# An adaptive layer and a mixture of experts on Trainium2: block 1's data ahead of chunk 1's weights, and its modulation inside chunk 0

## The chip, the cores and the metric

The kernel runs on one core of a Trainium2 chip. The metric is the device time of one launch in microseconds (us); lower is better. The engines are named as in the profile: PE is TensorE's matmul (PEld its weight load), DVE VectorE, ACT ScalarE, POOL GpSimd, SP SyncE, which here only issues transfers.

## The reference

x is 64 batches of 32 tokens of 128 features. Two layers are applied, each added to its input. Cut to what matters:

```python
# layer 0: modulated, demodulated linear map
ys = cond * (1 / sqrt(128))                       # 64 x 128, one row per batch
d = rsqrt((ys * ys) @ (weight * weight) + 1e-8)
x1 = x + ((x * ys[:, None, :]) @ weight) * d[:, None, :]
# layer 1: two shared experts of 256 and eight routed ones of 128
shared = sum(silu(x1 @ w1[e].T) * (x1 @ w3[e].T) @ w2[e].T for e in range(2)) / 2
s = sigmoid(concat(x1, cond per token) @ W_router.T)
gates = top-2 of (s + router_bias), s of the two over their sum
routed = sum(gelu(x1 @ r1[e].T) @ r2[e].T * gates[:, e] for e in range(8))
out = x1 + (shared + routed) / 4
```

## The kernel before

Features lie on the 128 partitions and the 2048 tokens along the free axis, in four blocks of 512 (NB = 4). The first block is worked in two halves of 256. All data is float32. A product of activations with weights is made of three passes in the format fp32r: each operand is split into a high part (a rounding copy on ACT, L271) and a low part (a subtraction on POOL, L511, or DVE, L355), and high by high, high by low and low by high are summed in PSUM. Products that must be float32 in one go (the modulation, L602 and L587; the demodulation, L598) show in the trace as two passes each.

Opening. SP issues the input transfers in a written order (L237 to L248): the condition, x's two halves of block 0, the weights of shared chunk 1 (L240), x's block 1 (L241), the weights of chunks 2 and 3 (L242), and so on. ACT issues the modulation weight and chunk 0's weights (L267, L268). DVE zeroes a tile (L357), and TensorE multiplies zeros ten times (WARM_BEFORE, L595). DVE squares the condition and the weight (L359 to L362), TensorE multiplies the squares (L598) and goes on with seven zero products (WARM_BETWEEN, L599, all in L592). ACT takes the root (L277), then runs a Silu on one element so that Silu's table is loaded early (L278). DVE makes the reciprocal (L364) and after it x times ys for the two halves (L368); TensorE multiplies both by the modulation weight (L602). DVE scales the product by the reciprocal (`rescale`, L375) and adds x (`residual`, L380): that is x1.

Shared chunks. `shared_up(n)` for n = 0 to 15 (block n // 4, chunk n % 4) makes two products from x1; ACT applies Silu to the first (L301), DVE multiplies by the second (L457, the hidden tile), ACT and POOL or DVE split it, and TensorE's `shared_down` follows SKEW = 5 chunks later. Chunk 0 is written by halves (L624 to L636): four products high and low weight by x_hi, then two by x_lo. ACT's copies of weights (`up_high`) stand between its other work: chunk 0's weights at L286, chunk 1's between x_hi of half 0 and x_hi of half 1 (L291), chunks 2 and 3 behind chunk 0's Silu (L303).

The modulation of block n + 1 follows chunk n, for n = 0 to 2 (L699 to L705): POOL has made x times ys for the block (`modulate`, L522), TensorE multiplies (L587), and DVE rescales and adds behind chunk n's hidden tile (L458 to L460). Every engine runs its instructions in the written order; semaphores join the engines, one wait each where the listing shows `wait_ge`. POOL's order is: the clearing of three tables, chunk 0's low weights, block 1's multiply, chunk 1's low weights (which wait for both x_lo halves), the multiplies of blocks 2 and 3, the low weights of chunks 2 and 3.

After that come the router (logits, a chain of small DVE operations spread over chunks 7 to 11, gates through DRAM to all partitions) and 32 routed experts' steps, each one product up, Gelu, gate and one product down, and the output.

Of the kernel before, what the change touches and what calls it, by code (L numbers as in the profile page):

```python
# [23 lines left out]
F32 = mybir.dt.float32  # L24
F32R = mybir.dt.float32r
ALU = mybir.AluOpType
ACT = mybir.ActivationFunctionType
AX_X = mybir.AxisListType.X

C = 128  # L30
BATCH = 64
# [3 lines left out]
NB = N // BLK  # L35
BPB = BLK // SEQ
# [14 lines left out]
XSCALE = float(C) ** -0.5  # L51
FAR = -3.0e38
WARM_BEFORE = 10
WARM_BETWEEN = 7

GATES_AFTER = 12
LOGITS_AFTER = {3: (0, 1), 4: (2,), 5: (3,)}
# [26 lines left out]
def build(nc, x_halves, x_blocks, cond_rows_in, w0, w_up_pairs, w_up_shared, w_up_routed, w_down_shared, w_down_routed, small_rows, out_blocks):  # L84
    gate_dram = nc.dram_tensor("gate_dram", (NB * E, BLK), F32, kind="Internal").ap()
    with ExitStack() as ctx:
# [122 lines left out]
        def tok(b):  # L209
            return bass.ds(b * BLK, BLK)  # L210

        def in_dram(pieces, i):

            return pieces[i * C:(i + 1) * C, :]
# [6 lines left out]
        def half(h):  # L221
            return bass.ds(h * HALF, HALF)
# [4 lines left out]
        def batches(t, at, n):  # L227

            return t[:, at:at + n].unsqueeze(2).broadcast_to([t.shape[0], n, SEQ])
# [5 lines left out]
        @block.sync  # L235
        def _(sp):
            sp.dma_start(cond_router[:], cond_rows_in).then_inc(in_cond, 16)  # L237
            for h in range(2):
                sp.dma_start(x[:, half(h)], in_dram(x_halves, h)).then_inc(in_x0[h], 16)
            sp.dma_start(up_w[:, 2 * C:4 * C], in_dram(w_up_pairs, 1)).then_inc(in_up_s[1], 16)  # L240
            sp.dma_start(x[:, tok(1)], in_dram(x_blocks, 0)).then_inc(in_x[1], 16)  # L241
            sp.dma_start(up_w[:, 4 * C:SH], w_up_shared).then_inc(in_up_s[2], 16)  # L242
            sp.dma_start(small[:], small_rows).then_inc(in_small, 16)
            for b in range(2, NB):
                sp.dma_start(x[:, tok(b)], in_dram(x_blocks, b - 1)).then_inc(in_x[b], 16)
            sp.dma_start(down_w[:, 0:SD], w_down_shared).then_inc(in_down_s, 16)
            sp.dma_start(up_w[:, SH:], w_up_routed).then_inc(in_up_r, 16)
            sp.dma_start(down_w[:, SD:], w_down_routed).then_inc(in_down_r, 16)  # L248
            sp.wait_ge(gate_rows_done, 1)
            sp.dma_start(gate_dram, gate_rows[:]).then_inc(gate_stored, 16)  # L250
            sp.wait_ge(gate_stored, 16)
            for m in range(NB * E):
                if m >= GRING:
                    sp.wait_ge(hidden_done, NS + m - GRING + 1)
                sp.dma_start(gate_wide[:, m % GRING, :], gate_dram[m:m + 1, :].broadcast_to([128, BLK])).then_inc(
                    gate_wide_in[m % GRING], 16)
            for b in range(NB - 1):
                sp.wait_ge(acc_taken, NB + b + 1)
                sp.dma_start(in_dram(out_blocks, b), result[:, tok(b)]).then_inc(out_done, 16)
            sp.wait_ge(acc_taken, 2 * NB)  # L260
            sp.dma_start(in_dram(out_blocks, NB - 1)[:, half(0)], result[:, last_half(0)]).then_inc(out_done, 16)
            sp.wait_ge(out_done, 16 * (NB + 1))
# [3 lines left out]
        def _(act):  # L266
# [8 lines left out]
            nc.scalar.activation(table[:, 0:1], eps[0:1, :], ACT.Sqrt)  # L275
            act.wait_ge(demod_mm, 1)
            nc.scalar.activation(demod_root[:], demod_ps, ACT.Sqrt, bias=eps[:]).then_inc(demod_root_done, 1)  # L277
            nc.scalar.activation(table[:, 1:2], eps[0:1, :], ACT.Silu)  # L278

            def up_high(piece, at, count):  # L280

# [68 lines left out]
        def _(dve):  # L350
# [3 lines left out]
            def sub(out, a, b):  # L354
                return nc.vector.tensor_tensor(out, a, b, ALU.subtract)  # L355

            nc.vector.memset(zeros.bitcast(F32), 0.0).then_inc(zeros_ready, 1)  # L357
            dve.wait_ge(in_cond, 16)
            nc.vector.scalar_tensor_tensor(ys_sq[:], cond, 1.0 / C, cond, ALU.mult, ALU.mult).then_inc(squares_ready, 1)  # L359
            nc.vector.tensor_scalar(ys[:], cond, XSCALE, None, ALU.mult).then_inc(ys_ready, 1)  # L360
            dve.wait_ge(in_mod_w, 16)
            mult(mod_sq[:], mod_w[:], mod_w[:]).then_inc(squares_ready, 1)  # L362
            dve.wait_ge(demod_root_done, 1)
            nc.vector.reciprocal(demod[:], demod_root[:]).then_inc(demod_ready, 1)  # L364
            dve.wait_ge(ys_ready, 1)
            for h in range(2):
                dve.wait_ge(in_x0[h], 16)
                mult(by_batch(xy[:, half(h)]), by_batch(x[:, half(h)]),  # L368
                     batches(ys, h * BPB // 2, BPB // 2)).then_inc(xy_dve, 1)
            dve.wait_ge(demod_ready, 1)  # L370

            def rescale(part, mod, first_batch, count):
# [14 lines left out]
                sub(x1_lo[:, half(h)], x1[:, half(h)], x1_hi[:, half(h)]).then_inc(x1_lo_dve, 1)  # L387
            dve.wait_ge(cond_rows_mm, 1)
            nc.vector.tensor_copy(cond_rows[:], cond_rows_ps).then_inc(cond_rows_done, 1)

            def wide(ap):
                return ap.unsqueeze(2).broadcast_to([128, TILES, E])
# [52 lines left out]
            for n in range(NS):  # L445
                gates_first, gates_later, gates_last = GATE_PLAN.get(n, (0, 0, 0))
                if n == TURN_AFTER:
                    dve.wait_ge(logit_mm, 1)
                    dve.wait_ge(cond_rows_done, 1)
                    nc.vector.tensor_tensor(by_batch(logit[:]), by_batch(logit_rows_ps[0:2 * NB * E, :]),  # L450
                                            batches(cond_rows, 0, BPB), ALU.add).then_inc(logit_done, 1)
                if n == TURN_AFTER + 1:
                    dve.wait_ge(score_done, 1)
                gate_step(gates_first)
                dve.wait_ge(act_done, n + 1)
                dve.wait_ge(mul_ready, n + 1)
                mult(hidden[:, n % RING, :], activated[:, n % ARING, :], up_ps[:, 2 * (n % 2) + 1, :]).then_inc(hidden_done, 1)  # L457
                if n + 1 < NB:  # L458
                    rescale(tok(n + 1), mod_ps[n + 1], (n + 1) * BPB, n + 3)
                    residual(tok(n + 1), mod_ps[n + 1], n + 3)  # L460
                gate_step(gates_later)
                for m in LOW_AFTER.get(n, ()):
                    low(m % RING, m)
                if n == TURN_AFTER:
                    dve.wait_ge(logit_turned, 1)
                    dve.wait_ge(low_logit_done, 1)
                    nc.vector.tensor_tensor(by_block(full_logit[:]).rearrange("p b t e -> p t b e"),
                                            logit_ps[:, :, 0, :].rearrange("p t (b e) -> p t b e", e=E),
                                            low_logit[:].rearrange("p t (b e) -> p t b e", e=E), ALU.add).then_inc(full_logit_done, 1)
                gate_step(gates_last)  # L470
                if n >= CH + SKEW and (n - SKEW) % CH == 0:
                    take_shared((n - SKEW) // CH - 1)
# [36 lines left out]
        def _(pool):  # L509
            def sub(out, full, upper):  # L510
                return nc.gpsimd.tensor_tensor(out, full, upper, ALU.subtract)  # L511

            nc.gpsimd.memset(eps[:], EPS).then_inc(eps_ready, 1)
            nc.gpsimd.memset(router_cond[:], 0.0).then_inc(router_zero, 1)
            nc.gpsimd.memset(router_hi[:].bitcast(F32), 0.0)
# [62 lines left out]
        def _(pe):  # L578
# [17 lines left out]

            pe.wait_ge(squares_ready, 2)
            nc.tensor.matmul(demod_ps, mod_sq[:], ys_sq[:], start=True, stop=True).then_inc(demod_mm, 1)  # L598
            keep_busy(WARM_BETWEEN)  # L599
            for h in range(2):  # L600
                pe.wait_ge(xy_dve, h + 1)
                nc.tensor.matmul(mod_half_ps[h], mod_w[:], xy[:, half(h)], start=True, stop=True).then_inc(mod_mm, 1)  # L602
# [7 lines left out]
            def shared_up(n):  # L610
# [11 lines left out]
                if n == 0:  # L622
                    pe.wait_ge(up_hi_s, 1)
                    for h in range(2):  # L624
                        outs = [up_ps[:, k, half(h)] for k in range(2)]
                        pe.wait_ge(x1_hi_done, h + 1)
                        for out, weights in zip(outs, (w1, w3)):
                            nc.tensor.matmul(out, up_hi[:, weights], x1_hi[:, half(h)], start=True, stop=False)
                        pe.wait_ge(up_lo_s, 1)
                        for out, weights in zip(outs, (w1, w3)):  # L630
                            nc.tensor.matmul(out, up_lo[:, weights], x1_hi[:, half(h)], start=False, stop=False)
                        pe.wait_ge(x1_lo_dve, h + 1)
                        for out, weights, ready in zip(outs, (w1, w3), (pre_ready, mul_ready)):
                            last = nc.tensor.matmul(out, up_hi[:, weights], x1_lo[:, half(h)], start=False, stop=True)
                            if h == 1:
                                last.then_inc(ready, 1)  # L636
                    return
# [58 lines left out]

            for n in range(NS):
                shared_up(n)
                if n + 1 < NB:  # L699
                    pe.wait_ge(xy_pool, n + 1)  # L700
                    if n + 1 == 2:
                        pe.wait_ge(x1_done, 2)
                    if n + 1 == 3:
                        pe.wait_ge(cond_rows_done, 1)
                    modulated(n + 1)  # L705
                if n >= SKEW:
                    shared_down(n - SKEW)
                for b in LOGITS_AFTER.get(n, ()):
                    logits(b)
                if n == TURN_AFTER:  # L710
                    turn_logits()
                if n == GATES_AFTER:
                    turn_gates()
# [109 lines left out]
```

## Time and profile before

| | |
|---|---|
| median of 3 runs | 96.66 us (96.28 to 96.76) |
| profiled execution, its own time | 96.4 us |
| its span, first to last instruction | 93.9 us |
| PE busy | 89.4 us (95%), 419 instructions |
| DVE busy | 72.3 us (77%), 129 instructions |
| ACT busy | 67.5 us (72%), 120 instructions |
| POOL busy | 43.7 us (47%), 47 instructions |

The span is what one profiled execution took from its first to its last instruction; the times of the runs are longer by what lies around it. Matmuls are pipelined: one that shows 0.42 us can be followed by the next after 0.21. Times of rows are in us from the start of the span. A row's parts are: start, duration, engine, line, operation, output<-inputs, sizes, count, and in brackets the idle time of the engine before it and what ended it. The chain of waits is the work followed back from the last instruction, at each step to what released it. The queue of an engine that issues transfers is marked with a q (SPq).

### The profile page before, as it was taken

What the parts mean: (1) busy time and instruction counts of PE and PEld (TensorE: products, weight loads), DVE (VectorE), ACT (ScalarE), POOL (GpSimd) and SP (SyncE); (2) the same over time, 40 slices, a digit from 0 to 9 for tenths busy, and PEclk for the clock granted to TensorE, in tenths of its full rate; (3) what the DMA queues carried; (4) which work ended last, traced back from release to release, by engine and by line L of the source; (5) the groups of instructions that cost most, each with busy time, mean ns of one, the idle gap of its engine ahead of it and who ended that gap; (6) DMA issues with size and microseconds to landing.
All of it is one profiled execution on the core that took longest, in us unless ns stands there. A gap on an engine that the chain in (4) does not pass through costs nothing.

```text
span 93.9 us, 1336 instructions
## 1 busy us (share of the span) xinstructions
PE 89.4 (95%) x419; PEld 73.0 (78%) x419; DVE 72.3 (77%) x129; ACT 67.5 (72%) x120; POOL 43.7 (47%) x47
## 2 busy tenths in 40 slices
PE   4997999999999999999999999999999999999980
PEld 4986666888788877888888888888888888888970
DVE  1377699999639999974699969699696996789740
ACT  2664679796798649749978887787787788779600
POOL 3136999925007999784131541505505235225500
PEclk9999999999999999999999999999999999999999
DMA  2979900000000000139996866667566665600203
GB/s 45 221 256 366 381 37 0 0 0 7 0 0 0 3 0 0 31 126 332 318 295 138 214 215 187 198 193 194 195 186 194 189 200 188 249 0 0 112 0 112
DMA packets 7397, 12.64 MB, mean 135 GB/s; under 512 B 960, under 2 KB 1984, under 8 KB 7392
## 3 DMA queue, kind: packets, MB, share of 16 engines
q1 hardware_dynamic: 6960, 12.24, 42.0%
q10 hardware_dynamic: 432, 0.33, 1.1%
q8 instruction: 3, 0.05, 0.2%
q14 instruction: 2, 0.02, 0.1%
HBM read 11.45 MB, written 1.11 MB: 134 GB/s over the span
## 4 chain that ended last, share of the span: by engine, by line
PE 93%; DVE 3%; issue 0%; DVEq 0%
PE up_ps L580 13%; PE up_ps L584 12%; PE up_ps L581 12%; PE acc_ps L584 10%; PE acc_ps L581 10%; PE acc_ps L580 10%; PE acc_ps L592 4%; PE misc_ps L584 3%; PE misc_ps L580 3%; PE misc_ps L581 3%; PE acc_ps L757 2%; PE acc_ps L761 2%; PE acc_ps L758 2%; PE misc_ps L587 2%; PE misc_ps L675 1%; PE misc_ps L676 1%
## 5 line engine op out<-in xcount | busy, mean ns | idle before, releaser
L511 POOL TENSOR_TENSOR hid_lo<-hidden,hid_hi 128x512 fp32r<-128x512 f32 x20 | 25.9, 1298 | 38.9 <-ACT hid_hi L271 38.9
L580 PE MATMUL up_ps<-x_hi,up_hi 128*128 128x512 f32 x50 | 21.1, 423 | 0.0
L584 PE MATMUL up_ps<-x_hi,up_lo 128*128 128x512 f32 x50 | 19.8, 397 | 0.0
L581 PE MATMUL up_ps<-x_lo,up_hi 128*128 128x512 f32 x50 | 19.6, 392 | 0.0
L271 ACT ACTIVATE hid_hi<-hidden 128x512 fp32r<-128x512 f32 x28 | 17.5, 624 | 2.5 <-DVE hidden L352 2.5
L584 PE MATMUL acc_ps<-hid_hi,down_lo 128*128 128x512 f32 x40 | 15.8, 394 | 0.0
L581 PE MATMUL acc_ps<-hid_lo,down_hi 128*128 128x512 f32 x40 | 15.7, 392 | 0.0
L580 PE MATMUL acc_ps<-hid_hi,down_hi 128*128 128x512 f32 x40 | 15.6, 390 | 0.0
L339 ACT ACTIVATE up_ps<-up_ps 128x512 f32<-128x512 f32 x20 | 11.6, 582 | 5.5 <-PE up_ps L584 5.5
L352 DVE TENSOR_TENSOR hidden<-activated,up_ps 128x512 f32<-128x512 f32 x16 | 10.9, 681 | 3.6 <-ACT activated L301 2.3
L301 ACT ACTIVATE activated<-up_ps 128x512 f32<-128x512 f32 x16 | 9.5, 593 | 5.5 <-PE up_ps L584 4.0
L352 DVE TENSOR_TENSOR up_ps<-up_ps,gate_wide 128x512 f32<-128x512 f32 x13 | 9.1, 699 | 3.5 <-ACT up_ps L339 2.7
L580 PEld LDWEIGHTS up_ps<-x_hi,up_hi 128*128 128x128 f32 x50 | 9.4, 188 | 2.9 <-issue 0.7
L581 PEld LDWEIGHTS up_ps<-x_lo,up_hi 128*128 128x128 f32 x50 | 9.4, 188 | 2.7 <-issue 0.7
L584 PEld LDWEIGHTS up_ps<-x_hi,up_lo 128*128 128x128 f32 x50 | 9.4, 188 | 2.2
L581 PEld LDWEIGHTS acc_ps<-hid_lo,down_hi 128*128 128x128 f32 x40 | 7.5, 188 | 1.9
L355 DVE TENSOR_TENSOR hid_lo<-up_ps,hid_hi 128x512 fp32r<-128x512 f32 x13 | 8.9, 681 | 0.0
L580 PEld LDWEIGHTS acc_ps<-hid_hi,down_hi 128*128 128x128 f32 x40 | 7.5, 188 | 1.6
L584 PEld LDWEIGHTS acc_ps<-hid_hi,down_lo 128*128 128x128 f32 x40 | 7.5, 188 | 1.6
L355 DVE TENSOR_TENSOR hid_lo<-hidden,hid_hi 128x512 fp32r<-128x512 f32 x8 | 8.7, 1096 | 0.0
L339 ACT ACTIVATE misc_ps<-misc_ps 128x512 f32<-128x512 f32 x12 | 7.0, 582 | 2.3 <-PE misc_ps L584 2.3
L271 ACT ACTIVATE hid_hi<-up_ps 128x512 fp32r<-128x512 f32 x13 | 7.7, 593 | 0.0
(112 smaller groups left out, 148.9 us busy)
## 6 DMA issues: line engine op xcount, KB each, us to landing
gate_wide<-gate_dram SPq DMA_DIRECT2D x32, 256.0 KB, 3.7
x<-x_blocks SPq DMA_DIRECT2D x3, 256.0 KB, 4.5
out_blocks<-xy SPq DMA_DIRECT2D x3, 256.0 KB, 3.4
up_w<-w_up_routed SPq DMA_DIRECT2D x1, 512.0 KB, 6.1
down_w<-w_down_routed SPq DMA_DIRECT2D x1, 512.0 KB, 6.8
x<-x_halves SPq DMA_DIRECT2D x2, 128.0 KB, 2.6
up_w<-w_up_shared SPq DMA_DIRECT2D x1, 256.0 KB, 4.6
down_w<-w_down_shared SPq DMA_DIRECT2D x1, 256.0 KB, 5.2
```

Source lines behind the costliest of these rows:

```text
L271: return nc.scalar.activation(out, in_, ACT.Copy)
L301: nc.scalar.activation(activated[:, n % ARING, :], up_ps[:, 2 * (n % 2), :], ACT.Silu).then_inc(act_done, 1)
L339: nc.scalar.activation(routed_ps[m % 6], routed_ps[m % 6], ACT.Gelu).then_inc(act_done, 1)
L352: return nc.vector.tensor_tensor(out, a, b, ALU.mult)
L355: return nc.vector.tensor_tensor(out, a, b, ALU.subtract)
L511: return nc.gpsimd.tensor_tensor(out, full, upper, ALU.subtract)
L580: nc.tensor.matmul(out, w_hi, v_hi, start=first, stop=False)
L581: nc.tensor.matmul(out, w_hi, v_lo, start=False, stop=False)
L584: return nc.tensor.matmul(out, w_lo, v_hi, start=False, stop=last)
L587: nc.tensor.matmul(mod_ps[b], mod_w[:], xy[:, tok(b)], start=True, stop=True).then_inc(mod_mm, 1)
L592: nc.tensor.matmul(acc_ps[:, 1, 0:HALF], zeros[:, 0:128], zeros, start=True, stop=True)
L757: nc.tensor.matmul(last_ps[h], down_hi[:, weights], upper, start=e == 0, stop=False)
```

## The change

In SP's queue x's block 1 is issued ahead of the weights of chunk 1. ACT's one-element Silu is gone. DVE no longer writes the zeros; POOL does, as its first instruction. DVE makes both multiplies of block 0 ahead of the reciprocal, and the rescale and residual of block 1 ahead of chunk 0's hidden tile. TensorE makes one zero product of 64 columns in float32 in place of seven of 256 in fp32r, and block 1's modulation inside chunk 0: behind half 0's four products with x_hi, ahead of its products with x_lo. What is computed stays the same.

```diff
-WARM_BETWEEN = 7
+WARM_BETWEEN = 1
...
             for h in range(2):
                 sp.dma_start(x[:, half(h)], in_dram(x_halves, h)).then_inc(in_x0[h], 16)
+            sp.dma_start(x[:, tok(1)], in_dram(x_blocks, 0)).then_inc(in_x[1], 16)
             sp.dma_start(up_w[:, 2 * C:4 * C], in_dram(w_up_pairs, 1)).then_inc(in_up_s[1], 16)
-            sp.dma_start(x[:, tok(1)], in_dram(x_blocks, 0)).then_inc(in_x[1], 16)
...
             nc.scalar.activation(demod_root[:], demod_ps, ACT.Sqrt, bias=eps[:]).then_inc(demod_root_done, 1)
-            nc.scalar.activation(table[:, 1:2], eps[0:1, :], ACT.Silu)
...
-            nc.vector.memset(zeros.bitcast(F32), 0.0).then_inc(zeros_ready, 1)
...
-            dve.wait_ge(demod_root_done, 1)
-            nc.vector.reciprocal(demod[:], demod_root[:]).then_inc(demod_ready, 1)
             dve.wait_ge(ys_ready, 1)
             for h in range(2):
                 dve.wait_ge(in_x0[h], 16)
                 mult(by_batch(xy[:, half(h)]), by_batch(x[:, half(h)]),
                      batches(ys, h * BPB // 2, BPB // 2)).then_inc(xy_dve, 1)
+            dve.wait_ge(demod_root_done, 1)
+            nc.vector.reciprocal(demod[:], demod_root[:]).then_inc(demod_ready, 1)
...
             nc.vector.tensor_copy(cond_rows[:], cond_rows_ps).then_inc(cond_rows_done, 1)
+            rescale(tok(1), mod_ps[1], BPB, 3)
+            residual(tok(1), mod_ps[1], 3)
...
-                if n + 1 < NB:
+                if 0 < n < NB - 1:
                     rescale(tok(n + 1), mod_ps[n + 1], (n + 1) * BPB, n + 3)
                     residual(tok(n + 1), mod_ps[n + 1], n + 3)
...
+            nc.gpsimd.memset(zeros.bitcast(F32), 0.0).then_inc(zeros_ready, 1)
             nc.gpsimd.memset(eps[:], EPS).then_inc(eps_ready, 1)
...
-            keep_busy(WARM_BETWEEN)
+            for _ in range(WARM_BETWEEN):
+                nc.tensor.matmul(acc_ps[:, 1, 0:BATCH], zeros[:, 0:C].bitcast(F32), zeros[:, 0:BATCH].bitcast(F32),
+                                 start=True, stop=True)
...
                         for out, weights in zip(outs, (w1, w3)):
                             nc.tensor.matmul(out, up_lo[:, weights], x1_hi[:, half(h)], start=False, stop=False)
+                        if h == 0:
+                            pe.wait_ge(xy_pool, 1)
+                            modulated(1)
                         pe.wait_ge(x1_lo_dve, h + 1)
...
-                if n + 1 < NB:
+                if 0 < n < NB - 1:
                     pe.wait_ge(xy_pool, n + 1)
```

## Rows read from the trace of the kernel before

**Rows 1.** The chain that ended last, its shares by engine (the page)
```profile
PE 93%; DVE 3%; issue 0%; DVEq 0%
```

**Rows 2.** Busy times by stretch; length, busy (instructions), granted clock, DMA share, GB/s
```profile
core 0: us, PE busy (x) PEld busy (x) DVE busy (x) ACT busy (x) POOL busy (x), PEclk, DMA share, GB/s
...
16.50:24.00 7.50, 7.50 (x34) 5.80 (x33) 7.45 (x10) 5.55 (x10) 4.09 (x3) 1.00 0.01 2
```

**Rows 3.** The chain in order of time, from 0 to 12 us; start, length
```profile
1.19 2.50 PE acc_ps L592 x10
3.69 0.32 PE up_ps L598 x2
4.01 1.60 PE acc_ps L592 x7
5.61 0.52 PE acc_ps L602 x2
...
9.24 0.23 PE up_ps L631 x2
...
9.70 0.86 PE acc_ps L587 x2
10.55 0.23 PE up_ps L580
```

**Rows 4.** Instructions in order of time, DVE, 4 to 11 us
```profile
4.39 0.55 DVE L364 RECIPROCAL demod<-demod_root 128x64 f32<-128x64 f32 x1 [1.20 <-ACT demod_root L277]
4.86 0.69 DVE L352 TENSOR_TENSOR xy<-x,ys 128x256 f32<-128x256 f32 x2
6.22 0.43 DVE L352 TENSOR_TENSOR acc_ps<-acc_ps,demod 128x256 f32<-128x256 f32 x1 [0.67 <-PE acc_ps L602]
...
7.83 0.99 DVE L355 TENSOR_TENSOR x_lo<-x,x_hi 128x256 fp32r<-128x256 f32 x2
...
10.25 0.69 DVE L352 TENSOR_TENSOR hidden<-activated,up_ps 128x512 f32<-128x512 f32 x1 [1.35 <-ACT activated L301]
```

**Rows 5.** The same view, ACT, 4 to 10 us
```profile
4.38 1.28 ACT L278 ACT_TABLE_LOAD   x1
...
7.47 0.40 ACT L271 ACTIVATE up_hi<-up_w 128x256 fp32r<-128x256 f32 x1
...
7.95 0.42 ACT L271 ACTIVATE x_hi<-x 128x256 fp32r<-128x256 f32 x1
...
9.62 0.60 ACT L301 ACTIVATE activated<-up_ps 128x512 f32<-128x512 f32 x1 [1.26 <-PE up_ps L634]
```

**Rows 6.** The same view, POOL, 7 to 13 us
```profile
7.11 1.05 POOL L524 TENSOR_TENSOR xy<-x,ys 128x512 f32<-128x512 f32 x1
...
8.96 0.74 POOL L511 TENSOR_TENSOR up_lo<-up_w,up_hi 128x256 fp32r<-128x256 f32 x1 [0.80 <-DVE x_lo L355]
...
11.68 1.44 POOL L511 TENSOR_TENSOR up_lo<-up_w,up_hi 128x256 fp32r<-128x256 f32 x2
```

**Rows 7.** SP's issues by time; issues by size and us to landing; L241's landing
```profile
1.18 0.90 SPq L239 DMA_DIRECT2D x<-x_halves  x2
...
2.12 0.43 SPq L240 DMA_DIRECT2D up_w<-w_up_pairs  x1
2.59 0.43 SPq L241 DMA_DIRECT2D x<-x_blocks  x1
...
x<-x_halves SPq DMA_DIRECT2D x2, 128.0 KB, 2.6
...
up_w<-w_up_pairs SPq DMA_DIRECT2D x1, 128.0 KB, 4.0
...
DMA to landing us min/median/max: 4.4/4.4/4.4
```

**Rows 8.** The first clearing of tiles by DVE and POOL, in order of time
```profile
0.86 0.27 DVE L357 MEMSET hid_lo<- 128x256 f32 x1 [0.86 <-PEq L817]
0.87 0.23 POOL L515 MEMSET router_hi<- 128x152 f32 x1
```

**Rows 9.** TensorE's first product of chunk 0 and its idle time before
```profile
7.71 0.48 PE L628 MATMUL up_ps<-x_hi,up_hi 128*128 128x256 f32 x2 [0.59 <-ACT x_hi L271]
```

## The prediction

> **What bounds the kernel now.** I read the chain of waits first, summed by engine: TensorE holds 93% of it [rows 1]. The busy times of a stretch in the middle say the same: TensorE is busy for all 7.50 us from 16.5 to 24 [rows 2]. From the moment the products of chunk 1 begin, the kernel ends a nearly fixed time later, so the change is worth what it moves that moment. Then the chain in order of time for the opening [rows 3]: TensorE's warming products (L592) end at 5.61, x's products with the modulation weight (L602) take 0.52, then DVE and ACT make x1, chunk 0's products run, block 1's modulation product (L587) takes 0.86 and chunk 1 starts at 10.55. By starts of instructions L587 begins at 9.54 (two passes) and chunk 1 follows 0.86 later, at 10.40. I work with this second clock: the number to beat is 10.40.
>
> **Edit 1, fewer warming products; x's multiply ahead of the reciprocal.** The halves of x are issued at 1.18 and 1.65 and land 2.6 later, at 3.75 and 4.3 [rows 7]. DVE multiplies them only at 4.86, because the reciprocal stands in front (4.39, 0.55, it waited 1.20 for ACT's root) [rows 4]. In the new order the multiplies (0.69 for both, which overlap; about 0.4 each) start at 3.77 and 4.34 and end at 4.15 and 4.75; the reciprocal runs from 4.75 to 5.30. On TensorE, L592's seven took 1.60, 0.23 each; one product of 64 columns in two passes replaces them, which I size by the demodulation product of the same shape, 0.32 [rows 3]. So TensorE is free at about 4.0 and takes half 0 at 4.3. But here it still runs slowly: an L592 product of 256 columns costs 0.23 and two of the same size in chunk 0 (L631) cost 0.23 together [rows 3]. That is a factor of two, and the clock's two levels are 1.2 and 2.4 GHz: the zero products ran at the lower. L587's two passes of 512 columns take 0.86 at the high level, so x's products, two passes of 256, cost 0.43 per half there and 0.86 at the low one. Half 0 ends near 5.35, half 1 near 6.05 if the clock rises about when it does now, 5.6. The rescale of half 0 starts 0.1 behind its product: 5.47 instead of 6.22 [rows 4], 0.75 earlier; the reciprocal (5.30) is in time. x1 of both halves comes 0.75 earlier with it: half 1, which ACT takes up at 7.95 now [rows 5], is ready at 7.2.
>
> **Edit 2, the explicit load of Silu's table.** It holds ACT from 4.38 for 1.28 [rows 5]. Without it the copy of chunk 0's weights runs at once, at about 4.35. The load does not vanish: Silu still needs its table, and the load goes in front of chunk 0's Silu, behind x_hi of half 1. Its cost on the path is bounded by nothing and 1.28. ACT idled 1.26 ahead of that Silu [rows 5]; in the new order x_hi of half 1 ends at about 7.75 and Silu is wanted near 9.7, so 1.28 fits with 0.6 to spare. I take nothing; the cover is this idle time, and if chunk 0 ended before 9.0 the load would show.
>
> **Edit 3, x's block 1 ahead of chunk 1's weights in SP's queue.** Both take one issue of 0.43; block 1 is issued at 2.12 instead of 2.59 and landed 4.4 after its issue, 6.99; the weights landed 4.0 after 2.12, at 6.1 [rows 7]. Later transfers keep their places. Block 1 can't land before 6.1, where half its bytes did from this place, nor, with fewer bytes ahead, later than 6.99. I take 6.55, its old landing less one issue interval, since the queue is the same. The weights then land where both were in before, near 7.0. Behind them on ACT stands x_hi of half 1: the copy of the weights (7.47 now, 0.40) goes to 7.0, and x_hi, at 7.95 now, starts at 7.33 although its x1 was ready at 7.2. DVE's x_lo of half 1 follows and ends near 8.2 (8.82 now: 0.99 for both from 7.83) [rows 4, 5]. Chunk 0's last products want it at 9.3: the wait is hidden by 1.1.
>
> **Edit 4, block 1's modulation inside chunk 0.** TensorE now waits there for POOL's xy of block 1, and every later product of chunk 0 is queued behind this wait. POOL started that multiply at 7.11, 0.12 after the landing, and took 1.05 [rows 6]. New: 6.67 to 7.72. (POOL's low parts of chunk 0's weights, 0.74 a piece, go ahead near 4.8: they want the copy of ACT and both multiplies of DVE.) Half 0's first products start at 7.71 now [rows 9] and 0.75 earlier in the new order, so the four with x_hi are done by about 7.5 and TensorE waits, about 0.3. L587 starts at 7.83, ends its passes at 8.69, and the remaining eight products of 256 columns (0.115 each, 0.92) end at 9.61. Chunk 1 follows at once, as no modulation stands between. Against 10.40 that is 0.79 earlier. This sum goes through POOL and the landing of block 1, no longer through DVE and the root.
>
> On DVE the rescale and residual of block 1 move ahead of chunk 0's hidden multiply: they wait for L587's end at 8.85 and take 0.69 each, to 10.35, in time of which DVE now idles 1.35 [rows 4]. Chunk 0's Silu ends at 10.3, so the hidden multiply (queued behind the residual) starts at 10.4 rather than 10.25; Chunk 1's six passes of 0.23 (its product at 10.55 begins them) and block 2's modulation of 0.86 put chunk 2 at 11.9, and TensorE wants the hidden tile only for its second half, near 12.6. POOL follows x_lo of half 1 (8.2) with chunk 1's low parts (0.74, to 9.0; wanted at 10.1), two multiplies of 1.05 for blocks 2 and 3 (to 11.1; the first wanted at 11.0, done at 10.1) and the low parts of chunks 2 and 3 (1.44 from 11.68 now) [rows 6], to 12.5; chunk 2's third pass wants the first of these at 12.4, and it is done at 11.8. So DVE and POOL keep up with the move of 0.8.
>
> **Edit 5, the zeros on POOL.** DVE wrote them in 0.27 from 0.86; POOL starts earlier, 0.74, and pays 0.23 for 152 columns [rows 8], so about 0.3. TensorE starts up to 0.1 earlier or later; the demodulation product waits for its weight anyway. The three memsets behind it slip 0.3 under ACT's table load and the transfers. Nothing.
>
> **Sum.** 0.79 off the span of 93.9, and off the profiled execution of 96.4 (2.5 lie around the span). The median of the runs, 96.66, stands 0.26 above the profiled one; I take the same step off it: 95.9. With block 1's landing at its ends the gain is 0.35 to 1.25: 95.4 to 96.3. This is the forecast, chance 0.66. What a measurement can tell from no change is about 0.5%, 0.48 us.
>
> **Rival, TensorE's clock rises late (slower).** Now TensorE goes from 1.19 to x's products without a break [rows 3], and the cheap products come only after that. The change opens holes: 0.3 at 4.0, about 0.4 ahead of chunk 0, 0.3 at 7.5. If these keep the low level, the modulation product costs 1.72 instead of 0.86 and the eight behind it 1.84 instead of 0.92 [rows 3], together 1.78 if the level holds through chunk 0: net 1.0 slower, 97.6. It decides from a rise after 10.3, where half of the time since 7.83 eats the gain of 0.79 and 0.48 more; a rise by 9.4 still leaves a gain or nothing. For it speaks that no row shows a rise across holes. Against it, the holes are small beside the work, and the level, once high, now stays so across 0.59 of idling ahead of L628 [rows 9]. Chance 0.13.
> The Trainium skill, TensorE: Matmul & The Clock Gate, "Why this matters for your kernels", asks that TensorE be kept busy continuously to reach the high level; read strictly it makes this rival the forecast, 97.6 against 95.9. The rows show only a run up without a hole, so they agree and do not test it.
>
> **Rival, the landing does not move (no change).** If block 1's transfer is limited by its own first packets and still lands at 6.99, chunk 1 starts at 10.05: gain 0.35, 96.3. That block 1 took 4.4 where x's halves took 2.6 [rows 7] speaks for something of its own. Chance 0.12.
>
> **Rival, the gain is given back later (no change).** DVE is busy 7.45 of 7.50 us between 16.5 and 24 [rows 2]; if its order, not TensorE's, sets the pace there, the early start is lost in waits for hidden multiplies. Against it, DVE's own work starts earlier by as much and TensorE shows no idle there. Left over: 0.1 to 0.3 gain, 96.5. Chance 0.09.
>
> **How the numbers follow.** Faster by over 0.5% (under 96.18): most of the forecast's 0.66, less the share of it with a late landing, plus a little of the rivals: 0.68. Slower (over 97.14): 0.12. Between: 0.20. The range is 95.2 to 96.9: the forecast's ends, the two rivals of no change, and a clock that rises somewhat late; the late clock through chunk 0 is left out.
>
> **What would show it.** In the profile after: L587's first product inside chunk 0 starting near 7.8, right behind POOL's xy; block 1 landing near 6.55; x's products at 4.3 and spaced 0.43; a table load between x_hi of half 1 and chunk 0's Silu that nobody waits for; chunk 1's first product near 9.6. Wrong would be: products of 256 columns spaced 0.21 after 7 us, POOL's xy still at 7.1, chunk 0's Silu waiting for its table, or new gaps on TensorE between 12 and 37 us.

## The result and the profile after

| | before | changed |
|---|---|---|
| all executions of the first measurement | 96.14 to 96.76 us, median 96.58 (6) | 95.08 to 97.97, median 97.34 (6) |
| ratio of executions near each kernel's fastest | | 0.9871 (95% interval 0.9832 to 0.9909) |
| profiled execution, its own time and span | 96.4, 93.9 us | 95.08, 92.9 us |

The ratio leaves out executions over 1.5% above a kernel's fastest, and of the changed kernel's six that was four, at 97.03 to 97.97; two were at 95.08 and 95.31. So the change makes the kernel 1.3% faster in some executions and 1% slower in others. A later measurement of the same kernel (r12 below) gave four of 14 at 95.15 to 95.77 and ten at 96.94 to 98.70. Over all 20, six lie under 95.8 and fourteen over 96.9, and the median is 97.10.

I call an execution of the changed kernel short (under 95.8) or long (over 96.9). The profiled execution was a short one. Its chain of waits in order of time (start, length), cut to what matters:

```profile
1.18 2.76 DMA x<-x_halves
...
4.04 0.80 DVE xy L351 x2
4.83 0.47 DVE demod L367
...
6.26 0.43 ACT x_hi L271
...
6.82 0.47 PE up_ps L631 x2
7.29 0.23 PE up_ps L634 x2
7.53 1.09 PE acc_ps L588 x2
8.62 0.24 PE up_ps L640 x2
...
9.32 0.23 PE up_ps L640 x2
9.54 0.23 PE up_ps L581
```

The zero products that stood in this chain before [rows 3] are gone; x's transfer, its multiply and the reciprocal stand there. Block 1's modulation (now L588) lies between the parts of chunk 0, and chunk 1 (L581) begins at 9.54 in the clock of the chain, where it was 10.55. By starts of instructions it is 9.38 against 10.40: 1.02, and the span is 1.0 shorter. The instructions of the same execution in order of time:

```profile
2.12 0.43 SPq L240 DMA_DIRECT2D x<-x_blocks  x1
...
4.51 0.70 PE L605 MATMUL acc_ps<-xy,mod_w 128*128 128x256 f32 x2
4.75 0.55 DVE L367 RECIPROCAL demod<-demod_root 128x64 f32<-128x64 f32 x1
...
6.39 1.05 POOL L525 TENSOR_TENSOR xy<-x,ys 128x512 f32<-128x512 f32 x1 [0.68 <-DMA x<-x_blocks]
...
7.49 1.28 ACT L300 ACT_TABLE_LOAD   x1
7.50 1.12 PE L588 MATMUL acc_ps<-xy,mod_w 128*128 128x512 f32 x2
...
9.38 0.39 PE L581 MATMUL up_ps<-x_hi,up_hi 128*128 128x512 f32 x1
...
9.47 0.60 ACT L300 ACTIVATE activated<-up_ps 128x512 f32<-128x512 f32 x1 [0.69 <-PE up_ps L640]
```

And the view of block 1's transfer (L240 now), from its issue to its landing:

```profile
DMA to landing us min/median/max: 4.1/4.1/4.1
```

Block 1 landed a little over 4.1 after 2.12, at 6.26, and POOL waited for it. The load of Silu's table lies from 7.49 to 8.78, and ACT idled 0.69 more before Silu had anything to work on: the load costs nothing here. From chunk 1's first product to the end of the span it is 83.5 in both kernels (93.9 less 10.40; 92.9 less 9.38), so the whole gain is made ahead of it. In the middle, TensorE is still without idle time, as in [rows 2]:

```profile
16.50:24.00 7.50, 7.50 (x35) 5.83 (x34) 7.50 (x10) 5.36 (x11) 3.17 (x3) 1.00 0.01 2
```

### The profile page after: what moved, and what is told of

Same layout as the page of the kernel before. It is cut to its first block, busy times and chain, and to the rows that moved or that the text cites. A ratio compares the mean times of both kernels' runs of the same rounds, so it can differ in the third digit from the quotient of the medians.

```text
span 92.9 us, 1325 instructions
## 1 busy us (share of the span) xinstructions
PE 88.5 (95%) x414; PEld 71.9 (77%) x414; DVE 72.5 (78%) x128; ACT 67.3 (72%) x119; POOL 43.9 (47%) x48
## 4 chain that ended last, share of the span: by engine, by line
PE 90%; DMA 3%; DVE 3%; issue 0%; ACT 0%; SPq 0%; DVEq 0%
PE up_ps L581 13%; PE up_ps L585 13%; PE up_ps L582 12%; PE acc_ps L585 10%; PE acc_ps L582 10%; PE acc_ps L581 10%; PE misc_ps L585 3%; PE misc_ps L581 3%; DMA x<-x_halves 3%; PE misc_ps L582 3%; PE acc_ps L763 2%; PE acc_ps L767 2%; PE acc_ps L764 2%; PE misc_ps L588 2%; PE acc_ps L588 1%; PE misc_ps L681 1%
## 5 line engine op out<-in xcount | busy, mean ns | idle before, releaser
L581 PE MATMUL up_ps<-x_hi,up_hi 128*128 128x512 f32 x50 | 20.7, 414 | 0.0
L581 PE MATMUL acc_ps<-hid_hi,down_hi 128*128 128x512 f32 x40 | 15.6, 390 | 0.0
L581 PEld LDWEIGHTS up_ps<-x_hi,up_hi 128*128 128x128 f32 x50 | 9.4, 188 | 2.6 <-issue 0.5
L581 PEld LDWEIGHTS acc_ps<-hid_hi,down_hi 128*128 128x128 f32 x40 | 7.5, 188 | 1.6
```

The costliest lines, as they stand in the source:

```text
L581: nc.tensor.matmul(out, w_hi, v_hi, start=first, stop=False)
```

## The experiments

Every kernel below has 11 to 14 executions. "Late" counts those over 97.4, above the gap in r1's times (96.04 to 97.47). By the bound of 96.9, which parts the changed kernel's times, only r5 has more, three at 97.00 to 97.25, and its times have no gap. The kernel before, beside them, had medians of 96.49 to 96.57 in 34 or 35 executions, and one late execution (98.61) in 103.

| kernel | median us | lowest to highest | late |
|---|---|---|---|
| r1, three dense zero products | 96.03 | 95.11 to 98.85 | 5 of 12 |
| r2, seven | 96.08 | 95.02 to 96.50 | 0 of 12 |
| r3, three, and four more later | 95.92 | 95.20 to 96.85 | 0 of 12 |
| r4, before with the thin product | 98.88 | 96.60 to 99.48 | 11 of 12 |
| r5, r3 without the swap | 96.60 | 95.69 to 97.25 | 0 of 12 |
| r6, r3 without the modulation inside | 95.94 | 95.63 to 97.84 | 1 of 11 |
| r7, r3 with the old order and seven | 96.23 | 95.75 to 96.75 | 0 of 12 |
| r8, r3 with the early table load | 95.89 | 95.53 to 96.38 | 0 of 12 |
| r9, r3 without swap and inside | 95.86 | 95.42 to 97.89 | 2 of 12 |
| r10, before with order and filling only | 96.26 | 95.80 to 96.79 | 0 of 12 |
| r11, r3 with two more | 95.88 | 95.47 to 96.25 | 0 of 11 |

**Why are there two groups of times?** Theory A was the prediction's slower rival: TensorE's clock rises late. Theory B blamed block 1's transfer. Four kernels test them, the first three made from the changed one.

r1:
```diff
-            for _ in range(WARM_BETWEEN):
-                nc.tensor.matmul(acc_ps[:, 1, 0:BATCH], zeros[:, 0:C].bitcast(F32), zeros[:, 0:BATCH].bitcast(F32),
-                                 start=True, stop=True)
+            keep_busy(3)
```

> The changed kernel, with three zero products of 256 columns in place of the one small product. Theory A (TensorE's clock rises late in most executions, because after the ten zero products only small products and a hole of 0.3 us follow): the times no longer fall into two groups; all executions within 1 us, near 95.1 to 95.6, 1% or more under the kernel before. Theory B (the two groups come from the transfers: block 1's landing varies with its new place in the queue): the two groups stay, 95.1 to 95.3 and 97.0 to 98.0.

r2 has `keep_busy(7)` there.

> The changed kernel with all seven zero products of 256 columns back. Theory A: one group of times; x's products start at 5.3 as before instead of 4.5, so x_hi comes at 7.1 and chunk 0's first four products end at 8.2 instead of 7.4; block 1's modulation is then limited by them: 0.6 to 0.8 slower than the fast executions of the changed kernel, 95.8 to 96.0. Theory B: two groups, 2 us or more apart.

r3 is r1 with this:
```diff
             last.then_inc(cond_rows_mm, 1)
+            keep_busy(4)
```

> As the kernel with three zero products, and four more of 256 columns behind the condition's rows, in the hole ahead of chunk 0. Theory A: if the hole ahead of chunk 0 also delays the clock, this one is in one group and the one without them is not; if it does not, both are the same within 0.3 us, 95.1 to 95.6, as four products at the high level (0.45 us) fit in the hole of 0.8. Theory B: two groups in both.

r4 is the kernel before with that edit reversed:
```diff
-            keep_busy(WARM_BETWEEN)
+            for _ in range(1):
+                nc.tensor.matmul(acc_ps[:, 1, 0:BATCH], zeros[:, 0:C].bitcast(F32), zeros[:, 0:BATCH].bitcast(F32),
+                                 start=True, stop=True)
```

> The kernel before, with its seven zero products replaced by the one small product; all else as before. x's multiplies still stand behind the reciprocal, so TensorE is idle from about 4.2 to 5.3. Theory A: this edit alone brings the second group: most executions 2 us or more above 96.6, at 98 to 99.5; the few with an early clock at 96.1 to 96.6. Theory B: one group, at 96.1 to 96.8, as the transfers are those of before.

r4 decides for A: with the transfers of before, this one edit moves 11 of 12 executions above 97.4, by over 2 us in the median. B fails there, and again in r2 and r3, which keep the new order of transfers and have one group. My expectation for r1 was wrong: three dense products leave 5 of 12 late, where the changed kernel had 14 of 20 long, and four more in the hole ahead of chunk 0 (r3) leave none of 12. How the four help isn't shown. In r3's profile the clock had risen before the first of them (its rows stand further down), and two kernels below with the same three and four, r6 and r9, had one and two late executions. The profile of r4, TensorE's instructions in order of time:

```profile
3.80 0.63 PE L600 MATMUL acc_ps<-hid_lo 128*128 128x64 f32 x2
5.28 1.22 PE L604 MATMUL acc_ps<-xy,mod_w 128*128 128x256 f32 x2 [0.84 <-DVE xy L352]
...
8.25 0.80 PE L630 MATMUL up_ps<-x_hi,up_hi 128*128 128x256 f32 x2
8.85 0.63 PE L633 MATMUL up_ps<-x_hi,up_lo 128*128 128x256 f32 x2
...
10.98 1.91 PE L587 MATMUL acc_ps<-xy,mod_w 128*128 128x512 f32 x2
```

**The changed kernel again**, unaltered, as r12:

> The changed kernel once more, unaltered, for the shares of the two groups of times. Theory A (clock late when the warming work is thin): more than half of the executions at 97.0 to 98.0, the rest at 95.0 to 95.8, on another chip too; in a profile of a long execution the passes of chunk 0 are 0.21 us apart. If the group of long times was an accident of one chip: nearly all at 95.0 to 95.8.

Ten of 14 executions were long, and this time the profile caught one (98.17, span 96.0). TensorE's instructions in order of time:

```profile
3.71 0.63 PE L601 MATMUL acc_ps<-hid_lo 128*128 128x64 f32 x2
4.84 1.22 PE L605 MATMUL acc_ps<-xy,mod_w 128*128 128x256 f32 x2 [0.49 <-DVE xy L351]
...
6.84 1.04 PE L609 MATMUL misc_ps<-cond_router,router_cond 128*64 128x16 f32 x8
...
8.83 1.91 PE L588 MATMUL acc_ps<-xy,mod_w 128*128 128x512 f32 x2
9.75 1.42 PE L640 MATMUL up_ps<-x_lo,up_hi 128*128 128x256 f32 x2
10.97 0.63 PE L631 MATMUL up_ps<-x_hi,up_hi 128*128 128x256 f32 x2
...
12.25 0.61 PE L581 MATMUL up_ps<-x_hi,up_hi 128*128 128x512 f32 x1
12.67 0.43 PE L582 MATMUL up_ps<-x_lo,up_hi 128*128 128x512 f32 x1
12.94 0.40 PE L585 MATMUL up_ps<-x_hi,up_lo 128*128 128x512 f32 x1
13.18 0.40 PE L581 MATMUL up_ps<-x_hi,up_hi 128*128 128x512 f32 x1
```

Read the starts: chunk 1's first pass is followed after 0.42, the next after 0.27, the later ones after 0.24. The clock stood at 1.2 GHz until about 12.7 and went to 2.4 GHz there. Chunk 1 began at 12.25 instead of 9.38, 2.9 later, and the span is 3.1 longer. Nothing else in the opening is of that size: block 1 landed at about 5.9 here, earlier than in the short execution. TensorE's weight load waited 0.68 for x's multiply here and 0.28 in the short one. That hole alone doesn't decide: it was 0.33 in r1's profile, a late execution, and 0.4 in r3's, which wasn't.

**Which edit carries the gain?** From here on r3, the kernel with filled holes, is the base, since a kernel with two groups can't show differences of a few tenths. r5 puts the two transfers back in their old order; r6 puts the modulation, rescale and residual of block 1 behind chunk 0 again:

```diff
-                        if h == 0:
-                            pe.wait_ge(xy_pool, 1)
-                            modulated(1)
...
-                if 0 < n < NB - 1:
+                if n < NB - 1:
```
r7 puts the reciprocal ahead of x's multiplies, with `keep_busy(7)`; r8 adds the one-element Silu behind the root.

> Base: the kernel with three zero products and four more behind the condition's rows (median 95.92, one group of times). Here chunk 1's weights go ahead of block 1 again, as before. Theory C (block 1's landing and POOL's multiply set the start of its modulation): block 1 lands near 7.0 to 7.2, POOL starts at 7.2, the modulation at 8.4 instead of 8.32: about 0.1 to 0.3 slower than the base, as the base is already held back by x's products. Theory D (the landing is on the path by itself): 0.5 or more slower.

> The same base, with block 1's modulation, rescale and residual behind chunk 0 again. The wait of TensorE for x_lo of half 0 comes back and the 0.86 us of the modulation stand behind chunk 0. Theory C: most of the change's gain is this edit: 0.5 to 0.8 slower than the base, 96.4 to 96.7. Theory E (the gain comes from x's products alone, and the place of the modulation only reorders busy work): within 0.2 of the base.

> The same base, with the reciprocal ahead of x's multiplies again and seven zero products, so that TensorE has no hole. x's products start at 5.3 to 5.4 as before. Theory C: x_hi of half 0 comes near 7.1, chunk 0's first four products end near 8.2, and the modulation (POOL ready at 7.4) is limited by them: about the time of the seven dense products, 96.1; no second group. Theory E: 0.5 or more above the base.

> The same base, with the one-element Silu back behind the root. ACT's copy of chunk 0's weights then comes at 5.8 instead of 4.3, POOL's low parts at 6.26 instead of 5.0, and with them POOL's multiply of block 1 at 7.0 instead of 6.4. What I costed at nothing in the prediction: theory F (it clears POOL's way): 0.2 to 0.5 slower than the base; theory G (costs nothing): within 0.15 of the base.

r5 is 0.68 slower than r3: theory D, against mine. TensorE and POOL in its profile:

```profile
7.25 1.05 POOL L525 TENSOR_TENSOR xy<-x,ys 128x512 f32<-128x512 f32 x1 [1.48 <-DMA x<-x_blocks]
...
7.27 0.47 PE L630 MATMUL up_ps<-x_hi,up_hi 128*128 128x256 f32 x2
7.58 0.40 PE L633 MATMUL up_ps<-x_hi,up_lo 128*128 128x256 f32 x2
8.36 1.13 PE L588 MATMUL acc_ps<-xy,mod_w 128*128 128x512 f32 x2 [0.38 <-POOL xy L525]
...
10.24 0.39 PE L581 MATMUL up_ps<-x_hi,up_hi 128*128 128x512 f32 x1
```

TensorE stands for 0.38 at the new wait, with eight products queued behind it. The clock rose earlier here than in r3's profile: half 0's first products began at 7.27, 0.58 earlier than there (7.85), and still chunk 1 began at 10.24, 0.13 later than there (10.11). So 0.7 went between the two, as much as the medians differ by. r6 is as fast as r3: theory E. r7 is 0.31 slower, between what C and E said. r8 costs nothing: theory G. The prediction's nothing for the table holds in this direction too.

r5 and r6 together are odd: undoing one half of a pair costs 0.68, the other half nothing. Two more, r9 with both halves undone and r10, the kernel before with only the order of the reciprocal changed, `keep_busy(3)` and the four later products:

> The base with three and four dense products (95.92), with both undone: chunk 1's weights ahead of block 1, and block 1's modulation behind chunk 0. Undoing the modulation's place alone gave 95.94, undoing the swap alone 96.60. Theory H (the swap matters only because the modulation inside chunk 0 waits for it; the pair is worth nothing): 95.8 to 96.1. Theory I (the swap is worth its 0.7 by itself): 96.5 to 96.7.

> The kernel before with x's multiplies ahead of the reciprocal, three dense zero products instead of seven and four behind the condition's rows; the transfers, the zeros on DVE, the early table load and the modulation's place as before. Theory H: this edit carries the whole gain, 95.8 to 96.1. Theory I: a good part of the gain is missing, 96.3 or more.

r9 has 95.86 against r3's 95.92: theory H. On this base the swap and the modulation inside chunk 0 are worth nothing as a pair, and the swap only takes back what the new wait costs. r10, at 96.26, has less than H wanted: 0.27 of the 0.6 or so. Its profile shows where x's head start went, in DVE's and TensorE's rows:

```profile
7.37 1.43 DVE L355 TENSOR_TENSOR x_lo<-x,x_hi 128x256 fp32r<-128x256 f32 x2
...
7.69 0.40 PE L632 MATMUL up_ps<-x_hi,up_lo 128*128 128x256 f32 x2
8.52 0.51 PE L635 MATMUL up_ps<-x_lo,up_hi 128*128 128x256 f32 x2 [0.43 <-DVE x_lo L355]
```

DVE began x_lo at 7.37, not 7.83, but both halves took 1.43 instead of 0.99 [rows 4], because POOL's multiply of block 1 ran from 7.13 to 8.18 beside the first of them. TensorE got half 0's x_lo at 8.5, as before. In r6 the same pair met POOL's multiply earlier (6.71 to 7.76):

```profile
7.24 1.13 DVE L354 TENSOR_TENSOR x_lo<-x,x_hi 128x256 fp32r<-128x256 f32 x2
...
8.09 0.50 PE L634 MATMUL up_ps<-x_lo,up_hi 128*128 128x256 f32 x2
```

What r9 has over r10 is the missing table load and the zeros on POOL. r9's profile is of a late execution, and its two x_lo took 0.96 and 0.41, so the 0.4 between the medians isn't traced to one of the two. It may be less: the ratios to the kernel before are 0.9942 (0.9916 to 0.9968) for r9 and 0.9973 (0.9948 to 0.9998) for r10, and these intervals overlap.

**A version that beats both.** r11:
```diff
-            keep_busy(3)
+            keep_busy(4)
...
                         if h == 0:
+                            keep_busy(1)
                             pe.wait_ge(xy_pool, 1)
```

> The base with four dense products behind the demodulation instead of three and one more ahead of block 1's modulation, so that fewer holes are left. If holes still delay the clock in some executions: the upper half of the times moves down, median 95.6 to 95.8. If what is left is the clock's own variation from one execution to the next: 95.8 to 96.1, spread 95.1 to 96.9 as in the base.

Its median (95.88) is that of r3, so filling still more of the holes gives nothing; its highest is 96.25 where r3's was 96.85, too few executions to call that a difference. r3 and r11 beat the kernel before (0.9921, interval 0.9893 to 0.995, and 0.9934, 0.9911 to 0.9959) and, over all executions, the changed one (97.10).

## Why the prediction was right, and where it was not

**The sum.** It forecast 0.79 for chunk 1's start and took 0.79 off the time; measured in the short execution 1.02 and 1.0 of span. The terms of the route that it named: landing 6.55 forecast, 6.26 measured; POOL's start 6.67 and 6.39; modulation 7.83 and 7.50. But that route was not the longer one alone. The profile's chain runs through x's halves, the reciprocal and x_hi, which the sum said it no longer did; TensorE's weight load waited only 0.17 for POOL at the modulation, so the two paths arrived almost together. x's path was that early for two reasons. Edit 1 let x's products begin at 4.51 instead of 5.41, and the clock rose at 4.45 by the trace's record, a microsecond before the 5.6 that I took. So chunk 0 began at 6.82 instead of 7.71, 0.89 earlier where 0.75 was forecast. The early clock was luck: nothing in the sum called for it. Two pieces of the working were also wrong. The low price of x's products, 0.86 per half, is 1.01 from start to start in r12 (4.84 to 5.85). And the upper end of the gain, 1.25, puts the modulation at 7.4, ahead of the 7.5 that the working itself has for half 0's products; by its own terms the end was 1.12.

**The size of the pair.** The sum booked the whole 0.79 on edits 3 and 4, as the path through them. On the filled base undoing both cost nothing (r9). There x's path is the later one (L603 is x's product, L607 the condition's rows, L593 the zero products): POOL's multiply ended at 7.36 in r3's profile and the modulation began at 8.32, behind four zero products and half 0's four:

```profile
5.79 0.98 PE L603 MATMUL misc_ps<-xy,mod_w 128*128 128x256 f32 x2
6.71 0.64 PE L607 MATMUL misc_ps<-cond_router,router_cond 128*64 128x16 f32 x8
7.28 0.74 PE L593 MATMUL acc_ps<-hid_lo 128*128 128x256 f32 x4
7.85 0.40 PE L630 MATMUL up_ps<-x_hi,up_hi 128*128 128x256 f32 x2
8.08 0.40 PE L633 MATMUL up_ps<-x_hi,up_lo 128*128 128x256 f32 x2
8.32 1.02 PE L588 MATMUL acc_ps<-xy,mod_w 128*128 128x512 f32 x2
```

The eight products of L607 take 0.64 here and 1.04 in r12, at the low level: in r3's profile the clock had risen before the four zero products, at 6.57 by the trace's record. The pair wasn't tested with a clock that rises as early as 4.45. An estimate from the short execution's rows leaves it little there too: DVE had half 0's x_lo at 7.72, and eight products (0.92) and the modulation (0.86) from then on begin chunk 1 at 9.5, where it began at 9.38. The cost of edit 2, nothing, and its cover held (0.69 of idling left; 0.6 forecast).

**Nothing for the zero products.** The step that failed is in edit 1: it priced the removed zero products by the place that they gave up on TensorE and left their effect on the clock to a rival at 0.13. Fourteen of 20 executions were long, and the long one that was profiled shows that rival: a low level through chunk 0 and into chunk 1. The chance was wrong by a lot. The price fits at the median, forecast 97.6 against 97.5 for the fourteen, but not in r12's profile, where chunk 1 began at 12.25 against 11.4 by the rival's sum. That sum slowed only the modulation and what follows; x's path was slow as well, so that the modulation itself began at 8.83 and not 7.83. My argument against it, small holes beside much work, and a level that stays up across 0.59 of idling [rows 9], compared unlike things: a clock that is up stays up across a hole, and that says nothing of one that has yet to rise. The rule that I cited from the Trainium skill (TensorE: Matmul & The Clock Gate, "Why this matters for your kernels"), continuous work on TensorE to reach the high level, agrees with the counts: r4, with its hole of 0.84 and thin products, was late in 11 of 12, and r2, with seven dense ones, in none of 12.

**The rivals of no change.** The landing did move, by 0.73. Nothing was given back in the middle (DVE 7.50 of 7.50 busy there, TensorE without idle time). Of the chances, 0.68 for faster fits the ratio, which is that of the short executions. Over all 20 the median is 97.10, slower than before and outside the forecast's 95.2 to 96.9, and slower had 0.12.

## What to carry to other kernels

Work that computes nothing may still set the clock. Before taking warming products away, ask what the clock will be when the real ones start, and give the holes in the run-up dense products, few enough that real ones hardly wait. Here that was three and four; in r3's profile the last four ended 0.4 behind x_hi, so fewer at the second place may do (not tried). Time such an edit in a dozen executions and look at all the times: here the ratio rested on two of six. When one edit adds a wait and another hurries what it waits for, undo both together: only then it shows whether the pair earned anything.

## What the hardware did that I had not expected

The clock's rise varies between executions of one kernel, and the opening changes the odds. By the trace's record it came between 4.4 and 7.0 us in ten profiles of this study and at 10.6 to 13.1 in the other four, with nothing in between, and executions with a late rise were some 1.5 to 3 us longer. Dense work didn't make the early rise certain: r9's, with three and four dense products, came at 10.60. What a run-up needs for the early rise was not measured beyond the kernels above.

DVE's subtraction of two SBUF tiles of 256 columns took 0.41 us alone (r3, r12) and up to 1.20 beside POOL's multiply (r5). In eight of the fourteen profiles (before, changed, r4, r5, r6, r8, r9, r10) the subtraction began while that multiply ran, and it ended 0.28 to 0.29 after the multiply, however early it had begun; in the other six nothing overlapped and it took 0.41 to 0.43. So it made little headway beside the multiply. The Trainium skill, GPSIMD Engine Reference, in its table of specifications, has GpSimd's access to SBUF shared with VectorE, with contention for instructions of two SBUF inputs; these rows agree.
